# A two-layer graph kernel on eight cores: x loaded in pieces by pairs of chunks, small inputs later, first kept tiles turned beside their units, tile 0 whole

## The chip, the cores and the metric

The kernel runs on the 8 cores of one Trainium2 chip. Each core computes 512 of the 4096 rows of the output. The time is the device time in microseconds of the slowest core. A profile is of one execution of its own, and its rows come from core 5 unless a row's heading names another core; times in it count from the first instruction of the core.

## What is computed

The adjacency matrix `adj` (4096 x 4096) is read twice, as the matrix of eigenvectors of the first layer and as the matrix of distances of the second:

```python
h = jnp.maximum(_layernorm(x, axis=-1), 0.0)
# first layer, with evecs = adj
x_spec = jnp.einsum('nk,nc->kc', evecs, h)
coefs = jnp.exp(-evals * t_eff)[:, None]
x = x + jnp.einsum('nk,kc->nc', evecs, coefs * x_spec)
h = jnp.maximum(_layernorm(x, axis=-1), 0.0)
# second layer, with dist_matrix = adj
msg = h @ W + B
sens = jnp.exp(-(1.0 / r - 1.0) ** 2 / (2.0 * 0.5 * 0.5))
weights = jnp.where(dist_matrix < 1.0, sens, 0.0)
x = x + weights @ msg
```

x is 4096 x 128. Every core computes the whole spectrum and the whole first layer by itself; only the last product is restricted to its own 512 rows.

## The kernel before, in words

The rows are numbered so that a core's own 512 come first. They are cut into 32 tiles of 128 rows and 8 chunks of 4 tiles.

**Units.** The work on `adj` is a list of units (`stream`, L50), each a block of 128 x 1024 floats (512 KB), and all engines walk through this one list by the unit's number `u`. Spectrum units (`adj` from `adj_nat`, one matrix tile by 1024 columns) sum h into the PSUM banks of their columns. The columns are done in three segments (`SEGMENTS`, L30): four banks, in units 0 to 63, two for each of the 32 tiles; then two and two banks, with one unit for each tile, among which own units stand. In the second and third segment tiles 0 to 3 are not first: `tile_order` (L72) puts tile 0 at place 10, tile 1 at place 15 and so on. Diffuse units (`adj_t`) multiply the scaled spectrum for one chunk of rows each. Own units are diffuse units of chunk 0; they are not loaded, since the spectrum units of tiles 0 to 3, turned, are these very numbers.

**Split and whole.** A product in float32 is split: ACT rounds a unit to `hi` (L647), VectorE subtracts to get `lo` (L784), and TensorE runs three fast matmuls for each of the unit's two banks, `hi` by the node's `hi` (L837), `hi` by its `lo` (L838) and `lo` by its `hi` (L843). A whole unit (`is_whole`, L114) skips both steps and is multiplied in float32 itself (L830), one matmul for each bank. Whole are the units of the tiles in `WHOLE_TILES` (L110), tile 20, and those of five groups of the diffuse part. `hi` has 5 slots and `lo` 3.

**Loads.** SyncE issues every load in the order of the units. `raw` has 11 slots of one unit. Load n waits until unit n - 11 has its `lo` (L467 to L470), or, where that unit is whole, until TensorE has used it; where it was one to be kept, also until TensorE has turned it. x is loaded by chunk at `max(2 * c, 8 * c - 16)` (L493), that is at units 0, 2, 4, 8, 16, 24, 32 and 40; the small inputs `evals`, `t`, `W` and the bias go out at unit 3 (L495).

**Normalisation.** `ln_at` (L151) gives the units at which VectorE and ACT normalise chunk c: statistics (L661), their sum (L671), four small steps of VectorE, two of ACT, ACT's four scalings (L552), ACT's rounding `node_hi` (L576) and VectorE's `node_lo` (L711). TensorE waits for them at the first unit of each chunk.

**Kept tiles.** The spectrum units of tiles 0 to 3 are turned by TensorE (eight transposes, L860) into two PSUM banks, from which VectorE (L706) or ACT (L581) copies them into `own`. `keep_at` (L185) says when. In the first segment eight units are kept (u 0 to 7); unit n is turned three units ahead, so that all of units 0 to 3 are turned ahead of unit 0, and copies 0, 1, 4 and 6 are VectorE's.

**End of a segment.** Some units after it ACT copies the sums out of the banks (L593), TensorE turns them, VectorE scales them (L723, which needs `coef` and so `evals` and `t`), ACT rounds them to `s_hi` and VectorE takes `s_lo` (L734). After the first segment these stand at units 68, 66, 71, 75 and 76.

## Time and profile before

| what | value |
|---|---|
| median of 3 runs | 462.61 us (462.19 to 463.68) |
| the profiled execution, its own time | 461.33 us |
| span of its slowest core (core 5) | 459.8 us |
| TensorE busy | 432.9 us, 94% of the span |
| VectorE busy | 373.6 us, 81% |
| ACT busy | 358.6 us, 78% |
| loads | 128.82 MB, mean 280 GB/s |
| mean granted TensorE clock, eight cores | 0.992 to 1.000 |

Busy shares are means over stages that have different limits. The page's table of 40 slices shows the DMA engines full, by tenths 9, for the first third or so of the span, with 197 GB/s in its first slice of 11.5 us and about 330 in those after it; TensorE's row has 3 and 7 tenths in its first two slices. The chain that ended last holds 72% of TensorE and 15% of DMA.

### The profile page before, as it was taken

How to read it: one execution, taken by the hardware profiler on the slowest of the kernel's cores; microseconds unless marked ns; L12 is line 12 of the kernel's file. 1: busy time of each engine (PE TensorE's matmuls, PEld its weight loads, DVE VectorE, ACT ScalarE, POOL GpSimd, SP SyncE). 2: the span in 40 equal slices, each digit the busy share in tenths (PEclk: the TensorE clock that was granted, in tenths of full speed). 3: DMA queues.
4: the chain of work that ended last, by engine and by line, in shares of the span. 5: the costliest groups of instructions: out<-in, count | busy, mean ns of one | idle time of the engine just before them, and what ended most of it. 6: DMA issues, size and time to landing. Idle time of an engine off the chain costs nothing.

```text
span 459.8 us, 7420 instructions; the slowest of 8 cores (455.4 to 459.8 us)
## 1 busy us (share of the span) xinstructions
PE 432.9 (94%) x1836; PEld 320.8 (70%) x1836; DVE 373.6 (81%) x538; ACT 358.6 (78%) x462; POOL 0.8 (0%) x8
## 2 busy tenths in 40 slices
PE   3799989989989999999999999999999999999995
PEld 2687666666777777787786686766767676767864
DVE  2699888787788879898887798969998976674993
ACT  4499687578679889899885789879989966476591
POOL 0000000000000000000000000000000000000000
PEclk9899999999999999999999999999999999999999
DMA  7999999999999998879878978999999999990000
GB/s 197 279 341 336 323 298 327 338 311 335 341 337 320 336 337 266 293 251 334 280 234 296 311 248 283 306 325 318 310 364 296 357 323 335 316 352 28 1 1 23
DMA packets 36472, 128.82 MB, mean 280 GB/s; under 512 B 4304, under 2 KB 4560, under 8 KB 36432
## 3 DMA queue, kind: packets, MB, share of 16 engines
q1 hardware_dynamic: 36432, 128.35, 85.1%
q8 instruction: 17, 0.28, 0.2%
q14 instruction: 23, 0.19, 0.2%
HBM read 128.07 MB, written 0.26 MB: 279 GB/s over the span
## 4 chain that ended last, share of the span: by engine, by line
PE 72%; DMA 15%; DVE 6%; issue 3%; ACT 3%; SPq 1%; DVEq 0%; ACTq 0%
PE ps L843 17%; PE ps L837 16%; PE ps L838 16%; PE ps L830 16%; DMA raw<-adj_nat 13%; PE ps L796 2%; PE ps L860 2%; DMA x<-x_in 2%; ACT hi L647 2%; PE ps L889 2%; DVE s_lo L784 1%; DVE s_hi L784 1%; DVE lo_slot L784 1%; SPq L497 1%; DVE bn L661 1%
## 5 line engine op out<-in xcount | busy, mean ns | idle before, releaser
L647 ACT ACTIVATE hi<-raw 128x1024 fp32r<-128x1024 f32 x201 | 206.8, 1052 | 50.4 <-PE ps L843 24.2
L837 PE MATMUL ps<-hi,node_hi 128*128 128x512 f32 x280 | 114.4, 409 | 3.6 <-ACT hi L647 2.6
L838 PE MATMUL ps<-hi,node_lo 128*128 128x512 f32 x280 | 109.8, 392 | 0.0
L784 DVE TENSOR_TENSOR lo_slot<-raw,hi 128x1024 fp32r<-128x1024 f32 x65 | 79.4, 1222 | 11.8 <-ACT hi L647 7.6
L837 PE MATMUL ps<-hi,s_hi 128*128 128x512 f32 x176 | 80.9, 459 | 0.0
L838 PE MATMUL ps<-hi,s_lo 128*128 128x512 f32 x176 | 68.8, 391 | 0.0
L830 PE MATMUL ps<-raw,s_whole 128*128 128x512 f32 x140 | 65.8, 592 | 0.0
L837 PEld LDWEIGHTS ps<-hi,node_hi 128*128 128x128 f32 x280 | 52.9, 189 | 18.4 <-issue 8.2
L838 PEld LDWEIGHTS ps<-hi,node_lo 128*128 128x128 f32 x280 | 52.9, 189 | 11.6 <-issue 1.4
L784 DVE TENSOR_TENSOR s_hi<-raw,hi 128x1024 fp32r<-128x1024 f32 x42 | 51.3, 1222 | 11.5 <-ACT hi L647 9.2
L784 DVE TENSOR_TENSOR s_lo<-raw,hi 128x1024 fp32r<-128x1024 f32 x42 | 51.4, 1223 | 7.8 <-ACT hi L647 3.9
L784 DVE TENSOR_TENSOR node_lo<-raw,hi 128x1024 fp32r<-128x1024 f32 x27 | 33.0, 1221 | 11.5 <-PE ps L843 9.7
L838 PEld LDWEIGHTS ps<-hi,s_lo 128*128 128x128 f32 x176 | 33.2, 188 | 12.0 <-issue 6.5
L837 PEld LDWEIGHTS ps<-hi,s_hi 128*128 128x128 f32 x176 | 33.1, 188 | 11.9 <-issue 6.5
L830 PEld LDWEIGHTS ps<-raw,s_whole 128*128 128x128 f32 x140 | 25.7, 189 | 18.9 <-issue 16.8
L784 DVE TENSOR_TENSOR node_hi<-raw,hi 128x1024 fp32r<-128x1024 f32 x25 | 30.5, 1218 | 10.2 <-ACT hi L647 5.2
L843 PE MATMUL ps<-lo_slot,node_hi 128*128 128x512 f32 x90 | 28.9, 402 | 3.3 <-DVE lo_slot L784 3.3
L647 ACT ACTIVATE hi<-own 128x1024 fp32r<-128x1024 f32 x27 | 27.7, 1051 | 3.4 <-PE ps L843 3.4
L860 PE MATMUL ps<-ident,raw 128*128 128x128 f32 x128 | 19.2, 302 | 10.8 <-DMA raw<-adj_nat 10.4
L843 PE MATMUL ps<-s_lo,node_hi 128*128 128x512 f32 x84 | 26.5, 397 | 2.0 <-DVE s_lo L784 1.9
L552 ACT ACTIVATE rows<-x,shift,rstd 128x128 f32<-128x128 f32 x64 | 26.3, 482 | 2.5 <-DVE shift L695 2.5
L843 PE MATMUL ps<-s_hi,node_hi 128*128 128x512 f32 x84 | 26.5, 397 | 1.8 <-DVE s_hi L784 1.8
(78 smaller groups left out, 502.2 us busy)
## 6 DMA issues: line engine op xcount, KB each, us to landing
raw<-adj_nat SPq DMA_DIRECT2D x128, 512.0 KB, 12.8
raw<-adj_t SPq DMA_DIRECT2D x112, 512.0 KB, 7.2
x<-x_in SPq DMA_DIRECT2D x8, 256.0 KB, 11.8
out<-x SPq DMA_DIRECT2D x1, 256.0 KB, 2.1
w_sb<-w_in SPq DMA_DIRECT2D x1, 64.0 KB, 6.7
b_sb<-b_in SPq DMA_DIRECT2D x1, 64.0 KB, 7.5
ev_sb<-evals SPq DMA_DIRECT2D x1, 16.0 KB, 7.4
t_sb<-t_in SPq DMA_DIRECT2D x1, 0.5 KB, 7.1
```

What stands on the lines that cost most here:

```text
L497: sp.dma_start(dst[:, :], src).then_inc(small_here, 16)
L552: last = nc.scalar.activation(rows[:, p, i], src[:, i], ACT.Identity, bias=shift[:, p, i:i + 1], scale=rstd[:, p, i:i + 1])
L647: nc.scalar.activation(hi_of(u), source(u), ACT.Copy).then_inc(hi_done, 1)
L661: last = nc.vector.bn_stats(bn[:, p, i], src[:, i])
L784: nc.vector.tensor_tensor(lo_of(u), source(u), hi_of(u).bitcast(F32), ALU.subtract).then_inc(lo_done, 1)
L796: last = nc.tensor.transpose(ps[:, dst, i * P:(i + 1) * P], src(i), ident[:, :])
L830: last = nc.tensor.matmul(ps[:, bank, :], still, source(u)[:, i * BANK:(i + 1) * BANK], start=first, stop=stop)
L837: nc.tensor.matmul(ps[:, bank, :], still_hi[:, tile, :], moving, start=first, stop=False)
L838: nc.tensor.matmul(ps[:, bank, :], still_lo[:, tile, :], moving, start=False, stop=False)
L843: last = nc.tensor.matmul(ps[:, bank, :], still_hi[:, tile, :], lo[:, i * BANK:(i + 1) * BANK], start=False, stop=stop)
L860: last = nc.tensor.transpose(ps[:, keep_bank(n) + j // BLOCK, j % BLOCK * P:(j % BLOCK + 1) * P], raw_of(v)[:, j * P:(j + 1) * P], ident[: ...
L889: last = nc.tensor.matmul(ps[:, MSG_BANK, i * C:(i + 1) * C], rows[:, m % 2, i, :], w_sb[:, :], start=True, stop=True)
```

## The change

Five things are changed.

- x is stored as one piece for each pair of chunks, and loaded in five transfers: chunk 0, chunk 1, then chunks 2 and 3, 4 and 5, 6 and 7 together. A pair's row of a partition is 4 KB in one run, where a chunk's is 2 KB. The loads stand at units 0, 3, 5, 16 and 32.
- `evals` and `t` are loaded at unit 20, `W` and the bias at unit 100; each pair has a semaphore of its own. VectorE's `t_neg` moves from unit 9 to 36, ACT's `coef` from 12 to 40.
- Chunk 2's normalisation starts at unit 3 instead of 1.
- In the first segment a kept unit is turned just ahead of its own matmuls. ACT copies kept units 0 and 1 at u + 2, VectorE copies 4 and 6 at u + 1.
- Tile 0 is whole instead of tile 20.

```diff
--- before.py
+++ after.py
@@ -40,6 +40,8 @@
 LO = 3
 MSG_CHUNKS = 5
 EPS = 1e-5
+X_LOADS = {0: (0, 1), 3: (1, 1), 5: (2, 2), 16: (4, 2), 32: (6, 2)}
+EVALS_AT, T_NEG_AT, COEF_AT, W_AT = 20, 36, 40, 100
 T_MIN = 1e-8
 R_TINY = float(2.0 ** -30)
 SIGN_OFF = 0x7FFFFFFF
@@ -95,7 +97,7 @@
 LAST = CHUNKS - 1
 
 KEPT = [u for u, unit in enumerate(UNITS) if unit[0] == SPECTRUM and unit[2] < BLOCK]
-KEPT_BY_DVE = (0, 1, 4, 6)
+KEPT_BY_DVE = (4, 6)
 
 KEEP_BANKS = ((4, 6), (6, 2), (2, 4))
 END = len(UNITS)
@@ -107,7 +109,7 @@
 
 
 
-WHOLE_TILES = (20,)
+WHOLE_TILES = (0,)
 WHOLE_GROUPS = (2, 4, 6, 8, 10)
 
 
@@ -152,7 +154,7 @@
 
     lags = LN_LAGS | {"centre": 15, "hi": 16, "h_lo": 17}
     end = max(BLOCK * SEGMENTS[0][1] // PIECES * c - 1, 0)
-    start = min(max(end - LN_SPAN, 1), end)
+    start = min(max(end - LN_SPAN, 2 * c - 1, 0), end)
     return {step: start + lag * (end - start) // lags["h_lo"] for step, lag in lags.items()}
 
 
@@ -187,10 +189,10 @@
 
     u = KEPT[n]
     first = UNITS[u][1] == 0
-    steps = {"turn": max(u - 3, 0) if first else u - 1, "act": None, "dve": None}
+    steps = {"turn": u if first else u - 1, "act": None, "dve": None}
     if n in KEPT_BY_DVE:
-        return steps | {"dve": max(u - 1, 0)}
-    return steps | {"act": u if first else u + 5}
+        return steps | {"dve": u + 1}
+    return steps | {"act": u + 2 if first else u + 5}
 
 
 WEIGHT_LAGS = {"mag": 0, "ln": 4, "inv": 5, "z": 7, "sq": 11, "exp": 12, "mask": 14}
@@ -243,7 +245,7 @@
     nc = bass.Bass("TRN2", target_bir_lowering=False, dynamic_dma_scratch_size=1024)
     adj_nat = nc.dram_tensor("adj_nat", [STRIPS, TILES, P, UNIT], F32, kind="ExternalInput").ap()
     adj_t = nc.dram_tensor("adj_t", [LAST, GROUPS, P, UNIT], F32, kind="ExternalInput").ap()
-    x_in = nc.dram_tensor("x_in", [P, TILES, C], F32, kind="ExternalInput").ap()
+    x_in = nc.dram_tensor("x_in", [CHUNKS // 2, P, 2 * BLOCK, C], F32, kind="ExternalInput").ap()
     evals = nc.dram_tensor("evals", [P, TILES], F32, kind="ExternalInput").ap()
     t_in = nc.dram_tensor("t_in", [P, 1], F32, kind="ExternalInput").ap()
     w_in = nc.dram_tensor("w_in", [C, C], F32, kind="ExternalInput").ap()
@@ -299,7 +301,8 @@
     MESSAGE_BANK, TURN_BANK, H2_BANK, MSG_BANK, OUT_BANK = 2, 3, 4, 5, 6
 
     x_here = [sem(f"x_here{c}") for c in range(CHUNKS)]
-    small_here = sem("small_here")
+    evals_here = sem("evals_here")
+    w_here = sem("w_here")
     raw_here = [sem(f"raw_here{i}") for i in range(RAW)]
     own_turned = sem("own_turned")
     dve_kept = sem("dve_kept")
@@ -489,12 +492,17 @@
         @block.sync
         def _(sp):
             for u in range(END):
-                for c in range(CHUNKS):
-                    if u == max(2 * c, BLOCK * SEGMENTS[0][1] // PIECES * c - 16):
-                        sp.dma_start(block_of(x, c), block_of(x_in, c)).then_inc(x_here[c], 16)
-                if u == 3:
-                    for dst, src in ((ev_sb, evals), (t_sb, t_in), (w_sb, w_in), (b_sb, b_in)):
-                        sp.dma_start(dst[:, :], src).then_inc(small_here, 16)
+                if u in X_LOADS:
+                    c, count = X_LOADS[u]
+                    at = c % 2 * BLOCK
+                    sp.dma_start(x[:, c * BLOCK:(c + count) * BLOCK, :],
+                                 x_in[c // 2, :, at:at + count * BLOCK, :]).then_inc(x_here[c], 16)
+                if u == EVALS_AT:
+                    for dst, src in ((ev_sb, evals), (t_sb, t_in)):
+                        sp.dma_start(dst[:, :], src).then_inc(evals_here, 16)
+                if u == W_AT:
+                    for dst, src in ((w_sb, w_in), (b_sb, b_in)):
+                        sp.dma_start(dst[:, :], src).then_inc(w_here, 16)
                 kind = UNITS[u][0]
                 if kind == MESSAGE:
                     continue
@@ -579,9 +587,9 @@
 
                     act.wait_ge(own_turned, n + 1)
                     nc.scalar.activation(*kept(n), ACT.Copy).then_inc(act_kept, 1)
-                if u == 12:
-
-                    act.wait_ge(small_here, 64)
+                if u == COEF_AT:
+
+                    act.wait_ge(evals_here, 32)
                     act.wait_ge(t_ready, 1)
                     nc.scalar.activation(coef[:, :], ev_sb[:, :], ACT.Exp, scale=t_neg[:, :]).then_inc(coef_ready, 1)
                 for f in here(SPEC_AT, "copy", u):
@@ -697,7 +705,7 @@
 
             for u in range(END + 1):
                 for c in here(LN_AT, "stats", u):
-                    dve.wait_ge(x_here[c], 16)
+                    dve.wait_ge(x_here[c if c < 2 else c - c % 2], 16)
                     ln_stats(c, block_of(x, c))
                 ln_steps(LN_AT, u, 0)
                 for n in here(KEEP_AT, "dve", u):
@@ -711,8 +719,8 @@
                     nc.vector.scalar_tensor_tensor(
                         out=parts_of(node_lo, c, WHOLE_TILES), in0=rows[:, c % 2, begin:end], scalar=0.0,
                         in1=parts_of(node_hi, c, WHOLE_TILES).bitcast(F32), op0=ALU.max, op1=ALU.subtract).then_inc(h_ready, 1)
-                if u == 9:
-                    dve.wait_ge(small_here, 64)
+                if u == T_NEG_AT:
+                    dve.wait_ge(evals_here, 32)
                     nc.vector.tensor_scalar(t_neg[:, :], t_sb[:, :], T_MIN, -1.0, ALU.max, ALU.mult)\
                         .then_inc(t_ready, 1)
                 for f in here(SPEC_AT, "scale", u):
@@ -746,6 +754,7 @@
                 ln_steps(TAIL_AT, u, CHUNKS)
                 for m in here(TAIL_AT, "bias", u):
 
+                    dve.wait_ge(w_here, 32)
                     dve.wait_ge(msg_summed, m + 1)
                     nc.vector.tensor_tensor(rows[:, m % 2],
                                             ps[:, MSG_BANK, :].rearrange("p (b c) -> p b c", b=BLOCK),
@@ -882,7 +891,7 @@
                 for m in here(TAIL_AT, "msg", u):
 
                     pe.wait_ge(h2t_ready, m + 1)
-                    pe.wait_ge(small_here, 64)
+                    pe.wait_ge(w_here, 32)
                     if m > 0:
                         pe.wait_ge(msg_biased, m)
                     for i in range(BLOCK):
@@ -912,7 +921,7 @@
         in_maps.append({
             "adj_nat": np.ascontiguousarray(nat),
             "adj_t": np.ascontiguousarray(turned),
-            "x_in": np.ascontiguousarray(x[order].reshape(TILES, P, C).transpose(1, 0, 2)),
+            "x_in": np.ascontiguousarray(x[order].reshape(CHUNKS // 2, 2 * BLOCK, P, C).transpose(0, 2, 1, 3)),
             "evals": np.ascontiguousarray(evals[order].reshape(TILES, P).T),
             "t_in": t, "w_in": w, "b_in": b,
         })
```

On SyncE, at the start of the program, before (x, raw and the small inputs by the names of their tiles; a row with xN is N instructions):

```order
L494 DMA x<-x_in 128x512
L515 DMA raw<-adj_nat 128x1024 x2
L494 DMA x<-x_in 128x512
L515 DMA raw<-adj_nat 128x1024
L497 DMA ev_sb<-evals 128x32
L497 DMA t_sb<-t_in 128x1
L497 DMA w_sb<-w_in 128x128
L497 DMA b_sb<-b_in 128x128
L515 DMA raw<-adj_nat 128x1024
L494 DMA x<-x_in 128x512
L515 DMA raw<-adj_nat 128x1024 x4
```

and with the change:

```order
L498 DMA x<-x_in 128x512
L523 DMA raw<-adj_nat 128x1024 x3
L498 DMA x<-x_in 128x512
L523 DMA raw<-adj_nat 128x1024 x2
L498 DMA x<-x_in 128x1024
L523 DMA raw<-adj_nat 128x1024 x6
L523 DMA raw<-adj_nat 128x1024 [waits unit_used,own_turned] x2
```

The four small inputs are gone from the start, and the third load of x carries two chunks, ahead of the sixth load of `raw` instead of the fifth.

On TensorE, at its start, before:

```order
L860 MATMUL ps<-ident,raw 128x128 [waits const_ready,raw_here0]
L860 MATMUL ps<-ident,raw 128x128 x7
L860 MATMUL ps<-ident,raw 128x128 [waits raw_here1]
L860 MATMUL ps<-ident,raw 128x128 x7
L860 MATMUL ps<-ident,raw 128x128 [waits raw_here2,dve_kept]
L860 MATMUL ps<-ident,raw 128x128 x7
L860 MATMUL ps<-ident,raw 128x128 [waits raw_here3,dve_kept]
L860 MATMUL ps<-ident,raw 128x128 x7
L837 MATMUL ps<-hi,node_hi 128x512 [waits h_ready,hi_done]
```

and with the change:

```order
L869 MATMUL ps<-ident,raw 128x128 [waits const_ready,raw_here0]
L869 MATMUL ps<-ident,raw 128x128 x7
L839 MATMUL ps<-raw,h_whole 128x512 [waits h_ready,raw_here0]
L839 MATMUL ps<-raw,h_whole 128x512
L869 MATMUL ps<-ident,raw 128x128 [waits raw_here1]
L869 MATMUL ps<-ident,raw 128x128 x7
L839 MATMUL ps<-raw,h_whole 128x512 [waits h_ready,raw_here1]
L839 MATMUL ps<-raw,h_whole 128x512
L869 MATMUL ps<-ident,raw 128x128 [waits raw_here2,act_kept]
```

Before, the first matmul of unit 0 stands behind the turning of four units; now it stands behind one, and needs no `hi`.

On VectorE, in the second segment, between the scaling of the first spectrum and the unit behind its `s_lo`, before:

```order
L723 TENSOR_TENSOR work<-ps,coef 128x512 [waits coef_ready,spec_turned] x4
L784 TENSOR_TENSOR lo_slot<-raw,hi 128x1024 [waits hi_done,unit_used]
L784 TENSOR_TENSOR s_hi<-raw,hi 128x1024 [waits hi_done,unit_used]
L784 TENSOR_TENSOR s_lo<-raw,hi 128x1024 [waits hi_done,unit_used]
L784 TENSOR_TENSOR lo_slot<-raw,hi 128x1024 [waits hi_done,unit_used]
L784 TENSOR_TENSOR s_hi<-raw,hi 128x1024 [waits hi_done,unit_used]
L734 TENSOR_TENSOR s_lo<-work,s_hi 128x512 [waits s_hi_ready]
```

and with the change:

```order
L731 TENSOR_TENSOR work<-ps,coef 128x512 [waits coef_ready,spec_turned] x4
L793 TENSOR_TENSOR lo_slot<-raw,hi 128x1024 [waits hi_done,unit_used]
L793 TENSOR_TENSOR s_hi<-raw,hi 128x1024 [waits hi_done,unit_used]
L793 TENSOR_TENSOR s_lo<-raw,hi 128x1024 [waits hi_done,unit_used]
L793 TENSOR_TENSOR lo_slot<-raw,hi 128x1024 [waits hi_done,unit_used]
L742 TENSOR_TENSOR s_lo<-work,s_hi 128x512 [waits s_hi_ready]
```

Between the two steps of the spectrum stand five `lo` before and four now: that of unit 74, tile 0's, is gone.

## Rows read from the trace of the kernel before

**Rows 1.** Spans and granted clock by core, cores 4 and 5 of eight.

```profile
core 4: 455.4 us, clock 1.000
core 5: 459.8 us, clock 0.996
```

**Rows 2.** ACT's four copies at the first segment's end, core 4, then core 5.

```profile
L593 ACT ACTIVATE work<-ps x4: 582/598/612, 123.4 to 124.8; 128x512 f32<-128x512 f32 x4
L593 ACT ACTIVATE work<-ps x4: 580/596/607, 127.5 to 128.9; 128x512 f32<-128x512 f32 x4
```

**Rows 3.** Chain of waits, core 5: start us, us, what.

```profile
111.57 13.58 DMA raw<-adj_nat
```

**Rows 4.** Stretches, cores 4, 5: us, PE, PEld, DVE, ACT, POOL, PEclk, DMA share, GB/s.

```profile
0.00:5.00 5.00, 0.00 (x0) 0.00 (x0) 0.00 (x0) 1.28 (x1) 0.77 (x8) 1.00 0.54 130
5.00:10.00 5.00, 2.16 (x10) 2.19 (x11) 2.19 (x14) 1.75 (x6) 0.00 (x0) 1.00 0.94 256
10.00:15.00 5.00, 3.43 (x15) 2.66 (x14) 4.52 (x7) 2.92 (x5) 0.00 (x0) 1.00 1.04 360
...
25.00:50.00 25.00, 24.41 (x112) 19.73 (x111) 24.34 (x47) 23.67 (x38) 0.00 (x0) 1.00 0.99 314
...
75.00:100.00 25.00, 23.09 (x86) 14.96 (x85) 18.04 (x34) 16.96 (x25) 0.00 (x0) 1.00 1.01 332
...
0.00:5.00 5.00, 0.00 (x0) 0.00 (x0) 0.77 (x4) 1.28 (x1) 0.77 (x8) 1.00 0.57 127
5.00:10.00 5.00, 2.05 (x10) 2.08 (x11) 1.31 (x11) 2.68 (x7) 0.00 (x0) 1.00 0.87 275
10.00:15.00 5.00, 3.08 (x16) 2.47 (x14) 4.52 (x7) 2.00 (x3) 0.00 (x0) 1.00 0.86 226
...
20.00:25.00 5.00, 5.00 (x33) 4.38 (x34) 3.65 (x5) 4.91 (x9) 0.00 (x0) 1.00 0.96 274
...
25.00:50.00 25.00, 23.78 (x110) 19.17 (x109) 24.37 (x50) 23.12 (x37) 0.00 (x0) 1.00 1.01 336
...
75.00:100.00 25.00, 23.28 (x88) 15.79 (x89) 18.79 (x33) 17.58 (x28) 0.00 (x0) 1.00 1.00 325
```

**Rows 5.** SyncE's issues, core 5 (start us, us); last, a load's issue to landing.

```profile
2.91 0.67 SPq L515 DMA_DIRECT2D raw<-adj_nat  x1
...
6.81 0.73 SPq L515 DMA_DIRECT2D raw<-adj_nat  x1
...
8.36 1.80 SPq L515 DMA_DIRECT2D raw<-adj_nat  x1
...
raw<-adj_nat SPq DMA_DIRECT2D x1, 512.0 KB, 8.5
```

**Rows 6.** Timeline of core 5's start; in brackets the idle time before, and its releaser.

```profile
15.55 1.60 PE L860 MATMUL ps<-ident,raw 128*128 128x128 f32 x8 [2.43 <-DMA raw<-adj_nat]
...
16.80 0.78 PE L837 MATMUL ps<-hi,node_hi 128*128 128x512 f32 x1
...
17.34 0.87 DVE L661 BATCH_NORM_STATS2 bn<-x 128x6 f32<-128x128 f32 x4 [1.90 <-DMA x<-x_in]
```

**Rows 7.** Split units, then a whole one, in the chain; ACT's `hi` (page).

```profile
156.09 0.45 PE ps L843 x2
157.45 0.45 PE ps L843 x2
157.91 1.72 PE ps L830 x4
...
L647 ACT ACTIVATE hi<-raw 128x1024 fp32r<-128x1024 f32 x201 | 206.8, 1052 | 50.4 <-PE ps L843 24.2
```

**Rows 8.** Timeline of core 5 behind the first segment.

```profile
142.64 1.23 DVE L784 TENSOR_TENSOR s_hi<-raw,hi 128x1024 fp32r<-128x1024 f32 x1 [1.54 <-ACT hi L647]
143.78 1.69 DVE L734 TENSOR_TENSOR s_lo<-work,s_hi 128x512 fp32r<-128x512 f32 x4
...
146.75 0.70 PE L843 MATMUL ps<-s_lo,node_hi 128*128 128x512 f32 x2 [0.98 <-DVE s_lo L784]
```

## The prediction

> **What bounds the kernel now.** I read the spans first. The profiled execution took 461.33 us and its slowest core spans 459.8 us; the other spans go down to 455.4 us [rows 1], so 1.5 us lie around the span. 461.33 is 1.28 us under the median of the runs, 462.61: I work out a difference against 461.33 and take it from 462.61.
>
> Next, where the cores part. The four copies of ACT that empty the first segment's banks begin at 123.4 us on core 4 and at 127.5 us on core 5 [rows 2]. Taken from their spans this leaves 332.0 and 332.3 us, and the same subtraction gives 331.8 to 332.8 us on all eight. What a core loses it has lost before the copies; after them all run the same 332 us.
>
> What limits that first part is in the chain of waits: on core 5 it goes back through loads of `raw` that take some 14 us each from issue to landing, up to the chain's last one at 111.57 us [rows 3]; behind that load it is TensorE for almost all the rest, as in the pieces of [rows 7]. The table of stretches says how far the loads are from full: at 75 to 100 us the DMA share is 1.00 and 1.01 on cores 5 and 4, which move 325 and 332 GB/s, 657 together [rows 4]. I read cores 4 and 5 as a pair: at 10 to 15 us core 4 moves 360 and core 5 226 GB/s, what one lacks the other has, and later the sum holds. 657 is what a pair gets when its queues are full. At 5 to 10 us it is 531, at 10 to 15 us 586, and before that 257 [rows 4]. The lost time is there.
>
> Why it is lost there is in SyncE's timeline: three loads of `raw` are issued by 3.6 us, then come four small inputs, and the fourth `raw` goes out at 6.81 us [rows 5]. It lands at 6.81 + 8.5 = 15.3 us, the one before at 2.91 + 8.5 = 11.4 (the row with 8.5 us reads alike for both). That is 3.9 us for 524 KB and four inputs of 144 KB together; at core 5's 325 GB/s the bytes are worth 2.1 us. SyncE then sits up to 1.8 us in one issue [rows 5], so with that many transfers under way it can't issue another, and four of those under way are small.
>
> TensorE is not the bound there, only late. It turns four kept tiles, waits 2.43 us until 15.55 us for the fourth `raw`, and begins unit 0 at 16.80; VectorE then waits 1.9 us for chunk 2 of x [rows 6].
>
> **The change, part by part.**
>
> *Small inputs later, x in five loads.* The four issues, 3.2 us from 3.58 to 6.81 us [rows 5], leave SyncE's queue at the start. In their place the pair stream should run at its full rate from about 5 us. The deficit of 5 to 15 us is (657 - 531) x 5 + (657 - 586) x 5 = 985 KB for the pair, 1.5 us at 657 GB/s. Weights and bias (128 KB a core, 0.26 MB a pair) go to unit 100, behind the copies, where TensorE is the bound: their bytes save another 0.4 us; under cover they cost nothing, and if that cover were gone the same 0.4 us. Evals and t come back at unit 20, still in the load-bound part. They are two of the four, with 16.5 of 144 KB; no row has their price alone. Bounds: nothing, and half of core 5's excess at the start, (3.9 - 2.1) / 2 = 0.9 us. I take 0.3, since their queue neighbours are then full loads. Bounds of this whole term: 0, if the slow start belongs to eight cores starting at once; and 2.9 us, if the ramp of 2 to 5 us goes too ((657 x 13 - 257 x 5 - 531 x 5 - 586 x 5) / 657 = 2.5, and 0.4). I take 1.5 + 0.4 - 0.3 = **1.6 us**. Who waits for the moved inputs: t_neg at VectorE's unit 36 and coef at ACT's unit 40, and SyncE issues unit 20's load when unit 9 gives its slot back, 27 units ahead of unit 36: at 1.6 us a unit (524 KB at 325 GB/s) 43 us, against some 14 us from issue to landing. No wait. Weights and bias are first needed behind the end of chunk 0's own units, tens of units after unit 100.
>
> *Rows of 4 KB instead of 2 KB.* Six of eight chunks of x travel in pairs. The trace mixes them with `raw`. Cores 4 and 5 together move 650 GB/s at 25 to 50 us, with loads of x in 2 KB rows among them, and 657 at 75 to 100 us, with at most the last one's end [rows 4]. That is 1.1%, of the 60 us over which x is loaded 0.6 us; the lower bound is 0. I take 0: a difference of 7 GB/s is as small as what any two stretches differ by.
> By the Trainium skill (HBM Reference, Specifications) the two cores of a pair share about 716 GB/s, about 358 each; by this rule the shared memory sets the rate and not the length of a row, and the term is 0. The trace agrees that a pair's sum holds while its split moves; 657 lies 8% under the page's figure, and by that 8% of room the term could be its upper bound.
>
> *Evener halves.* Core 4 leads core 5 by 4.1 us at the copies, and the lead arises at 10 to 15 us, when core 5's share is 0.86 and core 4's 1.04 [rows 2, 4]. The slowest core pays half of it, 2.05 us, on top of its pair's mean. With large loads only at the front fewer dips are left to hand bandwidth to the neighbour. Bounds: 0 and 2.05; I take **0.8 us**, below the middle, since nothing in the program evens the cores.
>
> *Tile 0 whole instead of tile 20.* The count stays: units 0, 1 and one in each later segment are exact instead of 40, 41 and two. A whole unit costs TensorE 4 x 0.43 = 1.72 us for 1.36 split (from 156.09 to 157.45 us), and saves ACT one `hi` of 1.05 [rows 7] and VectorE one `lo` of 1.23 us [rows 8]. In the first segment TensorE's +0.72 and -0.72 lie under the loads; VectorE loses its relief in a stretch in which it is 75% busy (18.79 of 25 us at 75 to 100 us, rows 4). In the second segment the whole unit moves from 84 to 74. There TensorE waits at 146.75 us 0.98 us for a `lo`, which stands behind 1.69 us of VectorE's L734 and a wait of 1.54 us for ACT's `hi` [rows 8]. One `lo` and one `hi` less ahead of it bring it 1.2 us sooner, and TensorE comes 0.36 us later: the wait goes, **1.0 us**; bounds 0 (ACT's copies ahead are late all the same) and 1.0. The 0.36 comes back at unit 84. Late next is nothing: from there TensorE has no gap for tens of us.
>
> *Kept tiles turned beside their units, two of VectorE's copies to ACT.* TensorE starts unit 0 when chunk 0's rows are normalised, near 11 us instead of 16.8, and frees slots some 5 us sooner. VectorE loses two copies and two `lo` (4.9 us), ACT gains two copies of 1.0 and loses two `hi`. All of it lies beside full queues: DMA share 0.96 at 20 to 25 us and 1.01 from there [rows 4]. On the path: 0. VectorE now waits for the pair of chunks 2 and 3, which ends 3.7 MB into the queue: at 265 to 325 GB/s from 2 us on, at 13 to 16 us; behind the wait stand the `lo` of units 3 and on and their slots. By then 14 loads are released, 8.4 MB with x, 26 us of work at 325 GB/s, so it costs nothing.
>
> Sum: 1.6 + 0.8 + 1.0 = 3.4 us; 461.33 becomes 457.9, and the median **459.2 us**.
>
> **The rivals.** (a) *The slow start is a ramp of the chip and not the small inputs.* For it: 257 GB/s a pair at 0 to 5 us, when no small input is under way. Then 0.4 - 0.3 of the first term stays, the halves stay uneven, the stall at 146 us goes: 0.1 + 1.0 = 1.1 us, 461.5. (b) *Larger gain:* the ramp, too, and half the lead beyond my value: 2.9 + 1.0 + 1.4 = 5.3, 457.3. (c) *Slower: ACT becomes the bound.* ACT takes two more copies right where it is 4.91 of 5 us busy (20 to 25 us, rows 4), every `hi` stands behind them, every slot behind its `hi` and `lo`. It decides once ACT lags so far that less than five of eleven loads are under way, (11 - 5) x 1.6 = 9.6 us; each us beyond is an empty queue. From 13.6 us on (chunk 0's rows done near 10, chunk 1's start, one copy) six `hi` of 1.05, six copies of 1.0 and chunk 1's 3 us make 29 us, where the loads of these units are there by some 24: a lag of 5 us at unit 8; at 15 us the gain of 3.4 turns into 5.4 lost, 2.0 us slower: 464.6. Against it: VectorE gets 4.9 us freer, ACT starts earlier. (d) *The change doesn't do what it says:* SyncE, held back by the number of transfers and not by their size, has no more bytes under way than before; then only the 1.0 and 0.4 stay: 461.2.
>
> **How the numbers follow.** Forecast 0.60, (b) 0.10, (a) 0.15, (d) 0.10, (c) 0.05. A measurement of this kernel tells 0.3%, 1.4 us, from no change: faster is below 461.2. The forecast's own spread, by its bounds without those of the rivals, is 457.7 (no price for evals, all of the lead) to 461.6 (0.9 for evals, no lead, no stall): 0.57 of its 0.60 lie under 461.2. With (b)'s 0.10 and half of (d)'s, which sits on the line: faster 0.72. Same: (a), the rest of (d) and of the forecast, 0.23. Slower 0.05. The range reaches from (b)'s 457.3 to (a)'s 461.5 with 0.3 for the runs' own spread: 457.3 to 461.8.
>
> **What would show it.** The pair's rate at 5 to 15 us near 650; the fourth `raw` landing near 11 us; the copies L593 answers to beginning at 125 us or sooner on the slowest core, and 331 us left behind them instead of 332; no wait of TensorE at the `lo` after VectorE's L734. Wrong: a pair's rate still near 550 there, a lead within a pair above 4 us, ACT's `hi` waiting for slots and not for loads at 20 to 60 us, or a tail that is still 332.

## The result

The changed kernel takes 457.76 us in the median of 4 runs (457.36 to 458.67), the kernel before 462.44 us beside it: a ratio of 0.9897, with a 95% interval of 0.9876 to 0.9917. That is 4.7 us faster (the interval is 3.8 to 5.7), where 3.4 were forecast (459.2 us, range 457.3 to 461.8).

### The profile page after: what moved, and what is told of

It is laid out like the page before. It is cut to its first block, busy times and chain, and to the rows that moved or that the text cites. A ratio compares the mean times of both kernels' runs of the same rounds, so it can differ in the third digit from the quotient of the medians.

```text
span 457.1 us, 7425 instructions; the slowest of 8 cores (453.9 to 457.1 us)
## 1 busy us (share of the span) xinstructions
PE 432.1 (95%) x1836; PEld 319.1 (70%) x1836; DVE 371.3 (81%) x536; ACT 361.6 (79%) x464; POOL 0.8 (0%) x8
## 4 chain that ended last, share of the span: by engine, by line
PE 72%; DMA 13%; DVE 6%; ACT 4%; issue 4%; DVEq 0%; ACTq 0%; SPq 0%
PE ps L839 17%; PE ps L852 17%; PE ps L846 16%; PE ps L847 16%; DMA raw<-adj_nat 12%; PE ps L805 2%; PE ps L869 2%; ACT hi L655 2%; PE ps L898 2%; ACT rows L560 1%; DVE lo_slot L793 1%; DVE s_lo L793 1%; DVE s_hi L793 1%; DMA x<-x_in 1%; DVE bn L669 1%
## 5 line engine op out<-in xcount | busy, mean ns | idle before, releaser
L793 DVE TENSOR_TENSOR lo_slot<-raw,hi 128x1024 fp32r<-128x1024 f32 x66 | 80.5, 1220 | 15.3 <-ACT hi L655 11.5
L793 DVE TENSOR_TENSOR s_hi<-raw,hi 128x1024 fp32r<-128x1024 f32 x41 | 50.0, 1221 | 6.4 <-ACT hi L655 4.1
L869 PE MATMUL ps<-ident,raw 128*128 128x128 f32 x128 | 17.9, 286 | 7.3 <-DMA raw<-adj_nat 7.3
## 6 DMA issues: line engine op xcount, KB each, us to landing
raw<-adj_nat SPq DMA_DIRECT2D x128, 512.0 KB, 13.2
```

The source lines that it names most:

```text
L793: nc.vector.tensor_tensor(lo_of(u), source(u), hi_of(u).bitcast(F32), ALU.subtract).then_inc(lo_done, 1)
L869: last = nc.tensor.transpose(ps[:, keep_bank(n) + j // BLOCK, j % BLOCK * P:(j % BLOCK + 1) * P], raw_of(v)[:, j * P:(j + 1) * P], ident[: ...
```

## The profile after

The profiled execution of the change took 458.67 us, the slowest of its four, and that of before 461.33, below all four of its own; the difference of the two profiles is therefore only 2.7 us, and I use them for places and not for the total. Spans and granted clock of the change, by core:

```profile
core 0: 454.3 us, clock 0.998
core 1: 455.6 us, clock 1.000
core 2: 454.8 us, clock 0.998
core 3: 454.4 us, clock 0.998
core 4: 454.3 us, clock 1.000
core 5: 457.1 us, clock 0.998
core 6: 453.9 us, clock 1.000
core 7: 456.4 us, clock 1.000
```

The copies at the end of the first segment (now L601), core 0, answer to [rows 2]; the first line is core 0 of before, the second core 0 of the change:

```profile
L593 ACT ACTIVATE work<-ps x4: 579/594/610, 127.2 to 128.6; 128x512 f32<-128x512 f32 x4
```

```profile
L601 ACT ACTIVATE work<-ps x4: 578/596/610, 123.2 to 124.6; 128x512 f32<-128x512 f32 x4
```

Over eight cores the copies begin at 125.8 us in the mean before (123.4 to 127.5) and at 123.8 us after (122.8 to 125.2). What is left behind them was 331.8 to 332.8 us and is 331.0 to 331.2 us on seven cores. So 2.0 us were won ahead of the copies and some 1.1 behind them, 3.1 in the mean of the cores; that the time fell by more is taken up behind the experiments. Core 5 is the exception: its tail, the time that is left behind the copies, is 332.7 us. Its timeline, late in the run, has most of it (start, us, then in brackets the idle time and its releaser):

```profile
399.95 1.06 ACT L655 ACTIVATE hi<-raw 128x1024 fp32r<-128x1024 f32 x1 [1.75 <-DMA raw<-adj_t]
400.91 0.58 ACT L618 ACTIVATE rows<-ps 128x512 f32<-128x512 f32 x1
...
401.74 0.63 PE L805 MATMUL ps<-ident,rows 128*128 128x128 f32 x4 [1.17 <-ACT rows L618]
```

ACT waits 1.75 us for a load, its next step comes late by that, and TensorE waits 1.2 us for that step; core 4 has no such wait behind 385 us. The DMA share on core 5 is 1.01 at 350 to 400 us, so here, too, a late load can reach TensorE.

The stretches of cores 4 and 5, as in [rows 4] (us, PE, PEld, DVE, ACT, POOL, PEclk, DMA share, GB/s):

```profile
0.00:5.00 5.00, 0.00 (x0) 0.00 (x0) 0.00 (x0) 1.28 (x1) 0.77 (x8) 1.00 0.38 70
5.00:10.00 5.00, 1.67 (x8) 1.57 (x8) 2.08 (x13) 0.81 (x3) 0.00 (x0) 1.00 0.92 287
10.00:15.00 5.00, 2.20 (x5) 0.93 (x4) 1.72 (x9) 2.89 (x8) 0.00 (x0) 1.00 1.05 363
...
25.00:50.00 25.00, 23.82 (x115) 18.82 (x115) 23.53 (x45) 23.18 (x38) 0.00 (x0) 1.00 0.99 330
...
0.00:5.00 5.00, 0.00 (x0) 0.00 (x0) 1.04 (x7) 1.28 (x1) 0.77 (x8) 1.00 0.35 103
5.00:10.00 5.00, 1.94 (x8) 1.57 (x8) 1.11 (x10) 2.87 (x8) 0.00 (x0) 1.00 0.95 280
10.00:15.00 5.00, 4.28 (x8) 2.12 (x9) 1.72 (x9) 2.15 (x4) 0.00 (x0) 1.00 1.04 369
...
25.00:50.00 25.00, 23.84 (x110) 18.75 (x110) 23.72 (x46) 22.88 (x35) 0.00 (x0) 1.00 1.00 335
```

At 10 to 15 us the pair moves 732 GB/s where it moved 586, more than the 657 I had taken as full. At 0 to 5 and 5 to 10 us together nothing was won (173 and 567 against 257 and 531), which is what rival (a) said of this stretch. SyncE's start, core 5, against [rows 5]:

```profile
1.07 0.38 SPq L498 DMA_DIRECT2D x<-x_in  x1
1.50 1.36 SPq L523 DMA_DIRECT2D raw<-adj_nat  x3
2.90 0.44 SPq L498 DMA_DIRECT2D x<-x_in  x1
3.39 1.56 SPq L523 DMA_DIRECT2D raw<-adj_nat  x2
4.99 0.45 SPq L498 DMA_DIRECT2D x<-x_in  x1
5.49 3.67 SPq L523 DMA_DIRECT2D raw<-adj_nat  x6
...
raw<-adj_nat SPq DMA_DIRECT2D x1, 512.0 KB, 9.2
```

The fourth `raw` goes out at 3.39 us instead of 6.81 and lands at 12.6 instead of 15.3; near 11 was forecast. TensorE's first matmul of unit 0, against [rows 6]:

```profile
10.72 3.75 PE L839 MATMUL ps<-raw,h_whole 128*128 128x512 f32 x4 [1.51 <-DVE node_lo L719]
11.40 0.87 DVE L669 BATCH_NORM_STATS2 bn<-x 128x6 f32<-128x128 f32 x4 [0.93 <-DMA x<-x_in]
```

The first matmul of unit 0 starts 6.1 us sooner, as reckoned. Behind the copies, the waits of TensorE on core 4 between 118 and 160 us (engine, what it did, releaser: us in all, times, longest) were two, 1.1 and 0.7 us for a `lo`; now:

```profile
PE ps L852 <- DVE lo_slot L793: 1.1, 1, 1.1
PE ps L852 <- DVE s_hi L793: 0.2, 1, 0.2
```

The one behind L734's work [rows 8] is gone. Nearly every sign that the forecast named has come: the pair's rate, the copies (125.2 us on the slowest core), the tail, the missing wait. None of them says which part of the change did it. The experiments do, and they overturn the largest term.

## The experiments

The kernel before took 462.44 us beside the change and 461.6 to 461.8 us beside the others, which were timed later, so I compare ratios; "copies" and "tail" are from one profiled execution of each, mean over eight cores, as is the last column over four pairs. I had set 0.3% as what tells a time from no change.

| kernel | ratio to before, 95% interval | copies, us | tail, us | GB/s a pair, 10 to 15 us |
|---|---|---|---|---|
| before | 1 | 125.8 | 332.2 | 577 |
| small inputs alone | 1.0009 (0.9997 to 1.0021) | 126.4 | 332.2 | 623 |
| tile 0 alone | 0.9968 (0.9957 to 0.9978) | 125.8 | 331.2 | 602 |
| turning order alone | 0.9995 (0.9979 to 1.0010) | 125.7 | 332.0 | 606 |
| x's store alone | 0.9988 (0.9977 to 1.0000) | 125.5 | 331.8 | 560 |
| x's five loads alone | 0.9965 (0.9953 to 0.9977) | 124.2 | 331.7 | 609 |
| x's store and loads | 0.9916 (0.9902 to 0.9931) | 123.1 | 331.8 | 674 |
| the same, and tile 0 | 0.9919 (0.9906 to 0.9932) | 124.1 | 331.2 | 698 |
| change, small inputs at unit 3 | 0.9907 (0.9894 to 0.9921) | 123.6 | 331.1 | 661 |
| change, turning order of before | 0.9903 (0.9887 to 0.9919) | 123.9 | 331.1 | 728 |
| change, x by chunk, 2 KB rows | 0.9925 (0.9905 to 0.9945) | 123.2 | 331.1 | 688 |
| change, tile 20 | 0.9934 (0.9921 to 0.9946) | 123.5 | 331.7 | 713 |
| change, scaling spread | 0.9896 (0.9881 to 0.9912) | 123.0 | 330.4 | 723 |
| the change | 0.9897 (0.9876 to 0.9917) | 123.8 | 331.3 | 714 |

**Small inputs alone.**

```diff
-                if u == 3:
-                    for dst, src in ((ev_sb, evals), (t_sb, t_in), (w_sb, w_in), (b_sb, b_in)):
+                if u == 20:
+                    for dst, src in ((ev_sb, evals), (t_sb, t_in)):
...
+                if u == 100:
+                    for dst, src in ((w_sb, w_in), (b_sb, b_in)):
...
```

> The kernel before with one part of the change: evals and t loaded at unit 20, weights and bias at unit 100. Theory (the small inputs hold up the start of the stream): a pair's rate at 10 to 15 us rises from about 570 to 650 GB/s and more, the fourth raw lands near 12 us instead of 15.3, the copies at the first segment's end begin about 1.6 us sooner in the mean of the cores, the tail behind them stays 332.2 us; 460.0 to 460.8 us, ratio 0.995 to 0.9965. Rival a (the slow start is a ramp of the chip): the rates of the first 15 us stay, the copies move by 0.1 us or so, 462.3 us, ratio 0.9995.

461.78 us before and 462.08 us with it: nothing, and the interval excludes the 0.995 to 0.9965 of my theory. The fourth `raw` landed 1.0 us sooner in the mean of the cores (14.3 us against 15.3) and the pair's rate at 10 to 15 us rose by 46 GB/s, but the copies came no sooner. The step "what the bytes lose in the first 15 us is lost at the end" fails with it.

**Tile 0 alone.**

```diff
-WHOLE_TILES = (20,)
+WHOLE_TILES = (0,)
```

> The kernel before with one part of the change: tile 0 whole instead of tile 20. Theory: nothing moves ahead of the copies of the first segment, the wait of 1 us for a lo near 146 us is gone on every core, the tail falls from 332.2 to about 331.2 us; 461.4 us, ratio 0.998. Rival (TensorE's start counts after all): exact units 0 and 1 free the first slots sooner, and the copies begin over 1 us sooner, 460.4 us or less, ratio 0.9955.

460.53 us, 0.9968: 1.5 us, with an interval of 1.0 to 2.0. The tail is 331.1 us on seven of eight cores and the copies stand where they were (125.8), so the part lies where it was put, behind the copies; the rival's sooner start isn't seen. Core 4's waits between 127 and 155 us show one `lo`, where before there were two between 118 and 160 us:

```profile
PE ps L843 <- DVE lo_slot L784: 1.1, 1, 1.1
```

**The change with the small inputs at unit 3 again.**

```diff
-EVALS_AT, T_NEG_AT, COEF_AT, W_AT = 20, 36, 40, 100
+EVALS_AT, T_NEG_AT, COEF_AT, W_AT = 3, 36, 40, 3
```

> The changed kernel with all four small inputs loaded at unit 3 again (their uses stay late). Theory: it gives back what the small inputs cost at the start, 1.6 us in the mean of the cores: 459.4 us, ratio to the kernel before 0.9935, a pair's rate at 10 to 15 us back near 600 GB/s. Rival a (ramp): 457.9 us, ratio 0.990, as the change. Third reading (other parts of the change cover the small inputs, since the loads under way are large now): no difference to the change in time, but the rate at 10 to 15 us lower.

0.9907, 457.72 us: not to be told from the change. What the third reading expects is what came: the rate at 10 to 15 us falls from 714 to 661 GB/s, and the copies don't move (123.6 us). Its reason, that other parts of the change cover the small inputs, isn't needed, since they cost nothing on the kernel before either.

**The change with tile 20.**

```diff
-WHOLE_TILES = (0,)
+WHOLE_TILES = (20,)
```

> The changed kernel with tile 20 whole again instead of tile 0. Theory: tail back at 332.2 us with the wait for a lo near 145 us, copies as in the change (124 us in the mean): 458.8 us, ratio 0.992. Rival (the exact first units bring the start): copies later by 1 us and more as well, 459.8 us or more, ratio 0.9945.

0.9934, 458.56 us: 1.7 us are given back. The copies are at 123.5 us, so the exact first units bring the start nothing; the tail goes up by half a microsecond or so, to 331.1 to 332.2 us. The time seems to move by more than that, but two of these ratios can't be told apart so finely: this kernel differs from "x's store and loads" (0.9916) only by the small inputs and the turning order, which did nothing alone, and yet stands at 0.9934.

**The change with the old turning order.**

```diff
-KEPT_BY_DVE = (4, 6)
+KEPT_BY_DVE = (0, 1, 4, 6)
...
-    steps = {"turn": u if first else u - 1, "act": None, "dve": None}
+    steps = {"turn": max(u - 3, 0) if first else u - 1, "act": None, "dve": None}
     if n in KEPT_BY_DVE:
-        return steps | {"dve": u + 1}
-    return steps | {"act": u + 2 if first else u + 5}
+        return steps | {"dve": max(u - 1, 0)}
+    return steps | {"act": u if first else u + 5}
```

> The changed kernel with the kept tiles turned up to three units ahead again, VectorE copying 0, 1, 4 and 6 as in the kernel before. Theory as predicted (the turning order lies under the loads): as the change, ratio to before 0.990. New theory after the first four runs (the engines' late start is on the path: they catch up with the loads only at 50 us and later, and the small inputs weren't the cause): copies in the mean back by 1 to 2 us, to about 125.3 us, ratio 0.993 to 0.994, tail still 331.1 us.

0.9903, copies at 123.9 us: the same as the change. The theory that I had formed after the first four runs, a late start of the engines on the path, fell with it.

**The turning order alone** (the same edit the other way, in the kernel before).

> The kernel before with only the new turning order and the new copies (ACT 0 and 1, VectorE 4 and 6). As predicted: TensorE starts sooner, the copies of the first segment don't move, ratio 1.000. New theory (the late start of the engines is on the path): the copies come 1 to 2 us sooner in the mean, 124 to 125 us, ratio 0.9955 to 0.998, tail 332.2 us.

0.9995, copies at 125.7 us. Together the two runs show the predicted 0.

**The change with x by chunk.**

```diff
-                    c, count = X_LOADS[u]
-                    at = c % 2 * BLOCK
-                    sp.dma_start(x[:, c * BLOCK:(c + count) * BLOCK, :],
-                                 x_in[c // 2, :, at:at + count * BLOCK, :]).then_inc(x_here[c], 16)
+                    first, count = X_LOADS[u]
+                    for c in range(first, first + count):
+                        at = c % 2 * BLOCK
+                        sp.dma_start(block_of(x, c), x_in[c // 2, :, at:at + BLOCK, :]).then_inc(x_here[c], 16)
...
```

> The changed kernel with x's pairs fetched as two loads of one chunk each, rows of 2 KB, at the same places of the queue. As predicted (rows of 4 KB are worth 0, at most 0.6 us): ratio 0.990. Rival (the length of the rows, or three loads fewer in a queue that is held by the number of loads, is what won the start): a pair's rate at 10 to 15 us falls from 714 to 650 GB/s or less, copies 1 us later, ratio 0.9925.

0.9925, with an interval that holds the change's ratio and the rival's alike. The copies at 123.2 us speak against the rival, so does the rate of 688 GB/s. I count neither the length of the rows nor the number of loads, eight here, as shown to matter once store and order are new.

**x's store and loads alone.** The kernel before with `X_LOADS`, the store of the change and chunk 2's normalisation at unit 3; small inputs at unit 3, turning order and tile 20 as before.

```diff
-                    if u == max(2 * c, BLOCK * SEGMENTS[0][1] // PIECES * c - 16):
-                        sp.dma_start(block_of(x, c), block_of(x_in, c)).then_inc(x_here[c], 16)
+                if u in X_LOADS:
...
+                    sp.dma_start(x[:, c * BLOCK:(c + count) * BLOCK, :],
+                                 x_in[c // 2, :, at:at + count * BLOCK, :]).then_inc(x_here[c], 16)
```

> The kernel before with x in five loads and chunk 2's normalisation at unit 3, all else as before. As predicted for the rows alone: ratio 0.999 to 1.000. Rival (x's new loads are the gain): copies 1 to 2 us sooner, ratio 0.996 to 0.9975, tail 332.2 us. Third reading (bytes at the start alone don't help while the engines start late): more bytes by 25 us than the 13.35 MB of a pair before, yet the copies where they were.

457.78 us against 461.71: 0.9916, 3.9 us. This one part, whose longer rows I had costed at 0, is most of the gain. It carries the later start of chunk 2's normalisation with it, and so do the five loads alone; no run has that step by itself. The rates of cores 4 and 5 at 5 to 10 and 10 to 15 us, with all four small inputs in the queue:

```profile
5.00:10.00 5.00, 1.68 (x8) 1.65 (x9) 2.08 (x13) 0.50 (x2) 0.00 (x0) 1.00 0.88 286
10.00:15.00 5.00, 4.45 (x23) 3.71 (x22) 4.16 (x5) 4.17 (x7) 0.00 (x0) 1.00 1.03 334
...
5.00:10.00 5.00, 2.57 (x11) 2.23 (x12) 2.00 (x10) 2.90 (x8) 0.00 (x0) 1.00 0.92 289
10.00:15.00 5.00, 3.50 (x22) 3.30 (x21) 3.99 (x8) 1.77 (x2) 0.00 (x0) 1.00 1.05 344
```

678 GB/s at 10 to 15 us, against 586 before [rows 4]: the small inputs don't prevent it.

**The store alone**: eight loads at their old units, from the new store.

```diff
...
-                        sp.dma_start(block_of(x, c), block_of(x_in, c)).then_inc(x_here[c], 16)
+                        at = c % 2 * BLOCK
+                        sp.dma_start(block_of(x, c), x_in[c // 2, :, at:at + BLOCK, :]).then_inc(x_here[c], 16)
```

> The kernel before with x stored by pairs of chunks, but its eight loads of one chunk each at their old units, rows of 2 KB; in the store a partition's rows of a chunk now lie 4 KB apart instead of 16 KB. Theory L (where the rows lie in memory is the gain): most of what all of x's new loads gave alone comes, a pair's rate at 10 to 15 us over 640 GB/s, copies near 123.5 us in the mean, ratio 0.9920 to 0.9935. Rival F (fewer and larger loads, and their order, are the gain): nothing, copies at 125.7, ratio 0.9990 to 1.0000.

**The five loads alone**: the loads of the change, at their units, from the old store.

```diff
...
+                    sp.dma_start(x[:, c * BLOCK:(c + count) * BLOCK, :],
+                                 x_in[:, c * BLOCK:(c + count) * BLOCK, :]).then_inc(x_here[c], 16)
```

> The kernel before with x in the five new loads but in its old store, rows of 4 KB at 16 KB distance. Theory L: little, copies 125 us or later, ratio 0.998 to 1.000. Rival F: as with all of x's part, copies near 123.2 us, ratio 0.9915 to 0.993. Both at half size: each is a part of it.

The store gives 0.9988, at the edge of nothing, and falls short of theory L; the loads give 0.9965, 1.6 us, and fall short of rival F. Each is a part, and the two together give 3.9 us where their sum is 2.2.

Where the other 1.7 us come from is in the spans of the eight cores in all runs. The time is the slowest core's, so it is made of the mean span and of what the slowest core lies behind it (the standard errors are 0.1 to 0.2 us and 0.1 to 0.3 us):

| kernel | runs | mean span, us | slowest core behind it, us |
|---|---|---|---|
| before, in the experiments' runs | 55 | 458.1 | 2.1 |
| small inputs alone | 11 | 458.2 | 2.4 |
| x's store alone | 12 | 457.4 | 2.2 |
| x's five loads alone | 5 | 455.9 | 2.6 |
| x's store and loads | 6 | 455.0 | 1.2 |
| the change | 4 | 455.2 | 1.2 |

In the mean span the two parts add up: 0.7 and 2.2 us alone, 3.1 together (2.9 against the kernel before in the same rounds). The slowest core's lag is another matter: neither part lessens it alone, and the two together take about 1 us off it.

**x's part and tile 0.** The two edits together on the kernel before.

> The kernel before with two parts of the change, x's loads and store and tile 0 whole; small inputs at unit 3 and the old turning order. If these two are all that counts: copies near 123.2 us, tail 331.1 us, ratio 0.9885 to 0.990, as the whole change. If the small inputs or the turning order count once x is mended: 0.991 or more.

0.9919, where 0.9885 to 0.990 was expected. Tile 0 brought 1.5 us on the kernel before and 1.7 in the whole change, but none on top of x's part: its tail fell from 331.8 to 331.2 us, its copies came 1.0 us later than without it. I have no cause for that. What tile 0 gives beside x's new loads is not settled by these runs.

**The scaling spread over four units**, an attempt at a better kernel.

```diff
+SCALE_STEP, SCALE_LEAD = (1, 0, 0), (1, 0, 0)
...
-                for f in here(SPEC_AT, "scale", u):
+                for f in range(len(SEGMENTS)):
                     for b in banks_of(f):
+                        if u != SPEC_AT[f]["scale"] + (b - SEGMENTS[f][0]) * SCALE_STEP[f] - SCALE_LEAD[f]:
+                            continue
```

> The changed kernel with the scaling of the first segment's four banks one bank a unit, at units 70 to 73, instead of all four (2.48 us) at unit 71. The one wait left on every core behind the first segment, 1.1 us for the lo of unit 71, should go: tail 330.0 instead of 331.1 us, copies unmoved, ratio 0.9875, 1 us under the change. Rival (VectorE is short there altogether, and the wait turns up at another lo of units 72 to 76): tail 331 us, ratio 0.990.

The wait of 1.1 us for a `lo` is gone on all eight cores (none for VectorE is over 0.2 us between 118 and 160 us), and VectorE's steps now alternate (core 4):

```profile
131.49 1.22 DVE L796 TENSOR_TENSOR lo_slot<-raw,hi 128x1024 fp32r<-128x1024 f32 x1
132.62 0.69 DVE L734 TENSOR_TENSOR work<-ps,coef 128x512 f32<-128x512 f32 x1
133.22 1.22 DVE L796 TENSOR_TENSOR s_hi<-raw,hi 128x1024 fp32r<-128x1024 f32 x1
134.36 0.69 DVE L734 TENSOR_TENSOR work<-ps,coef 128x512 f32<-128x512 f32 x1
```

The tail is 330.3 to 330.6 us on all eight cores, 0.7 us shorter instead of 1.1. In time, 456.69 us against 461.63, 0.9896, which can't be told from the change's 0.9897. The wait was real, the gain is not shown.

## What x's loads changed

If the early rate counted, moving the small inputs away would have helped. So I took from the trace of each core how much it had moved by the start of its copies, and set it against what it needs by then. The copies stand in ACT's order behind unit 67's `hi`, which needs 68 loads of 0.524 MB, x and the small inputs loaded by then: 37.90 MB, and 37.77 without weights and bias. That this load sets the time is plain from the trace: on all eight cores of all fourteen kernels the copies begin 1.1 us after unit 67's load has landed. The DMA view of core 0 from 0 to its copies, in before (127.2 us) and in the kernel with x's part alone (121.2 us):

```profile
DMA packets 12215, 40.54 MB, mean 319 GB/s; under 512 B 1605, under 2 KB 1861, under 8 KB 12205
```

```profile
DMA packets 11356, 38.98 MB, mean 322 GB/s; under 512 B 1511, under 2 KB 1767, under 8 KB 11346
```

The mean rate is nearly the same; what differs is how much more than the needed 37.90 MB had been moved, 2.64 and 1.08 MB. The last column is the time between the first and the last of the sixteen signals by which unit 67's load reports its parts. In the mean over eight cores:

| kernel | MB by the copies | of it ahead of need | GB/s from 0 to the copies | first to last part, us |
|---|---|---|---|---|
| small inputs alone | 40.08 | 2.31 | 317.0 | 7.7 |
| before | 39.99 | 2.09 | 318.0 | 8.0 |
| tile 0 alone | 39.97 | 2.07 | 317.8 | 7.8 |
| turning order alone | 39.96 | 2.06 | 317.9 | 7.4 |
| x's store alone | 39.59 | 1.69 | 315.4 | 5.4 |
| x's five loads alone | 39.53 | 1.63 | 318.4 | 5.3 |
| x's store and loads | 39.34 | 1.44 | 319.5 | 4.3 |
| the change | 39.39 | 1.62 | 318.2 | 5.0 |

The copies begin at the MB divided by the rate, since that is how the rate is taken: 39.99 / 318.0 gives 125.8 us, 39.34 / 319.5 gives 123.1 us. Of these 2.7 us, 2.0 are 0.65 MB at 318 GB/s moved ahead of need, and about 0.6 us are the rate. In the store alone the rate counts as well: 0.40 MB less were moved ahead, worth 1.3 us, but the rate was 2.6 GB/s lower, which costs 1.0 us, and the copies came only 0.3 us sooner. So the queues were busy in before too, but with parts of loads whose turn was later, while unit 67's last parts came late. A load counts as landed when all of its parts have, and before, the parts of one load were further apart: the last column falls from 8.0 to 5.4 and 5.3 us with one part of the new loads and to 4.3 us with both. Over the 68 loads this distance grows on the way, in the kernel before from 2.4 us in the first four to 7.9 in the last twelve, with x's store and loads from 1.6 to 4.3. The two go together in these kernels; no run changes the distance by itself. Which parts are late, and why x's rows 16 KB apart and x's place in the queue spread them, the trace doesn't show by DMA engine; this stays open.

## Why the prediction was right, and where not

The time is within the range and on the side that was forecast, but partly by luck: the largest term measured nothing, a term put at 0 measured most of the gain, and the two errors partly make up for each other. Only the tail and the evener cores came in the size that was forecast.

- *Small inputs later, 1.6 us*: failed. Alone 1.0009, out of the change no difference. The failing step is "the pair stream should run at its full rate from about 5 us" turned into time: rates of the first 15 us were read as bytes lost, where the bytes of the whole first part were moved at 318 GB/s either way. Rival (a) was nearer: 5 to 10 us stayed at 539 GB/s a pair in the mean, before and after. That this is a ramp of the chip is not shown; it is only not the small inputs. The 0.4 us for weights and bias, 0.13 MB less by the copies, isn't seen either: alone, the interval ends at a gain of 0.14 us.
- *x in longer rows and fewer loads, 0, at most 0.6 us*: failed; x's store and loads alone give 3.9 us. I priced the length of a row by the rate of a stretch and never the distance of the rows in memory, the place of x's loads in the queue or the wait of a load for its last part. The row length itself may well be worth the 0 (0.9925 with 2 KB rows, copies at 123.2 us). The Trainium skill (HBM Reference, Specifications) has the two cores of a pair share about 716 GB/s; that the length of a row then doesn't count was my own step from it. The pairs' 646 to 676 GB/s in stretches of 25 us lie under that figure, and the 732 of cores 4 and 5 at 10 to 15 us 2% over it, in a stretch of 5 us. The rates at 25 to 125 us are alike before and after, so the term was missed by looking for it in a rate.
- *Rival (d)*, SyncE held by the number of transfers: not borne out. The kernel with x by chunk has all eight loads of x, and its copies are at 123.2 us. And my reading that SyncE can't issue another transfer with some nine under way was wrong: in the row of six issues above (5.49 us, 3.67 us for all) the last two begin with ten and eleven transfers not yet landed, and take 0.4 and 0.6 us.
- *Evener halves, 0.8 us*: right in size, about 1 us (2.1 to 1.2 us behind the mean span), wrong in its cause. It comes with x's store and loads together (1.2 us), with all four small inputs still at the front, and not with the small inputs moved away (2.4 us).
- *Tile 0, 1.0 us*: right in place. Alone the wait is gone, the tail 1.0 us shorter and the time 1.5 us, with an interval that begins at 1.0. Beside x's new loads, which shorten the tail by 0.4 us themselves, it takes only 0.6 us off the tail, and its share of the time is not settled.
- *Turning and copies, 0*: right. TensorE starts 6 us sooner, and it is worth nothing.
- *Rival (c)*, ACT as the bound: between 60 and 124 us ACT waits 13.2 us for loads in the mean of the cores, and waited 14.4 before. It has room.

So the total was near because a term that was wrongly given and one that was wrongly left out are both of the same first 124 us. The 4.7 us are some 2 ahead of the copies and 1 behind them in the mean of the cores, and about 1 by which the slowest core lies nearer to the mean; the kernel before also took 0.7 us more beside the change than in the later runs, which would be the rest.

## What to carry to other kernels

A stream that shows full queues can still be late: compare what has been moved by the time of a use with what that use needs, not only rates. Where a load reports its parts one by one, look at how far the first and the last are apart. Price a reordered or regrouped load by an experiment of its own, since here the same bytes of x in other loads at other places of the queue, from a store in which they lie closer, gave 3.9 us, while 144 KB of small inputs at the head of the queue cost nothing that could be told. Signs that come true don't show the cause: nearly all of the forecast's did, and its largest term was nothing. And a gap seen at the start is no term of the sum until something shows that the end moves with it.

## What the runs showed of the hardware that I had not expected

- A pair of cores moved 732 GB/s for 5 us (cores 4 and 5 at 10 to 15 us), where in before and change the pairs move 646 to 676 in stretches of 25 us between 25 and 125 us.
- Two halves of an edit that gave 0.5 us (interval 0 to 1.1) and 1.6 us (1.1 to 2.2) alone gave 3.9 us (3.2 to 4.5) together; about 1 us of it is the slowest core, which neither half moved alone.
- A first stretch with a 137 GB/s higher rate (577 to 714 at 10 to 15 us) and one 84 GB/s higher (577 to 661) ended at the same time.
- The sixteen parts of one 512 KB load landed 8.0 us apart before and 4.3 us apart with x's new store and loads, at 318.0 and 319.5 GB/s: a full queue whose loads complete later.
